# A selective scan over 28 rounds a unit: softplus moved to TensorE and ScalarE over two rounds, the unit's rounds written out

### What is the reference?

```python
dbl = einsum('bkdl,kcd->bkcl', xs, x_proj_W)              # xs: the image in four orders
dts, Bmat, Cmat = split(dbl, [R, R + N], axis=2)          # R = 4, N = 16 states
delta = softplus(einsum('bkrl,kdr->bkdl', dts, dt_W) + dt_b)
A = -exp(A_logs)
h = h * exp(delta * A) + (delta * u) * B                  # one step along l
y = einsum('bkdn,bkn->bkd', h, C)
```

### What does the change do?

z (the projection before softplus) and its first ScalarE functions run three rounds ahead, the rest of softplus two. The minimum and the sum on VectorE and two operations on GpSimd give way to seven TensorE matmuls against a diagonal (128 columns in, 448 out) and two more ScalarE operations. delta u moves from GpSimd to VectorE, and half of the scan input of group 2 from VectorE to GpSimd, for which each spread brings one more row of B (6 rows in place of 5). The two `sum_states` of a group become one of four matmuls. `keep` is issued ahead of the store. All 28 rounds of a unit are written out.

```diff
-            wb = sb("wb", [P, 2, 2 * NG + NK + 1, CH], scope=s)
+            wb = sb("wb", [P, 2, 2 * NG + NK + 2, CH], scope=s)
             def turns(eng, body):
                 with eng.Fori(0, UNITS) as u:
                     for i in range(K):
-                        body(Turn(u, i, 0))
-                        with eng.Fori(0, 2) as c2:
-                            for a in (1, 2):
-                                body(Turn(u, i, a, c2))
-                        for a in (5, 6):
+                        for a in range(NC):
                             body(Turn(u, i, a))
 # SyncE
-                        src = bc_dram[p:p + 1].rearrange("o (k j) l -> o j k l", j=NJ)[:, j, NK - 1:, :]
-                        sp.dma_start(at[:, BL:CN + NK, :], src.to_broadcast([DG, NK + 1, CH])).then_inc(w, 16)
+                        src = bc_dram[p:p + 1].rearrange("o (k j) l -> o j k l", j=NJ)[:, j, NK - 2:, :]
+                        sp.dma_start(at[:, BL:CN + NK, :], src.to_broadcast([DG, NK + 2, CH])).then_inc(w, 16)
 # TensorE
-                def sum_states(T, off, s):
-                    pe.wait_ge(p_s, done(PAIRS, T.t(off), s))
...
+                def sum_states(T, off, k):
+                    pe.wait_ge(p_s, done(PAIRS, T.t(off), 2 * k + 1))
+                    if k == 0:
+                        pe.wait_ge(yev, done(1, T.t(off - 1)))
+                    for g in range(NG):
+                        mm = pe.matmul(y_ps[g * DG:(g + 1) * DG, 0:CH], sum_n[:],
+                                       prod[:, (2 * k + g // 2) % 4, g % 2, :],
+                                       start=(k == 0), stop=(k == NK - 1), tile_position=(0, g * DG))
+                    mm.then_inc(y_mm, 1)
+                def prep_small(T, off):
+                    pe.wait_ge(dt_r, done(1, t))
+                    pe.wait_ge(dt_u, done(1, t - 1))
+                    pe.matmul(S, ident[:], da[:], start=True, stop=False)
+                    pe.matmul(S, ident[:], de[:], start=False, stop=False)
+                    pe.matmul(S, neg_ident[:], dq[:], start=False, stop=True).then_inc(dt_w, 1)
+                def prep_delta(T, off):
+                    pe.wait_ge(dt_ln, done(1, T.t(off)))
+                    pe.matmul(S, neg_log[:], ones[:, 0:1].to_broadcast([P, CH]), start=True, stop=False)
+                    pe.matmul(S, ident[:], dq[:], start=False, stop=False)
+                    pe.matmul(S, ident[:], dr[:], start=False, stop=False)
+                    pe.matmul(S, ident[:], da[:], start=False, stop=True).then_inc(dt_mm, 1)
                 def body(T):                     # TensorE's order in a round, after
+                    spread_b(T, 0, 1); prep_small(T, 2)
+                    sum_states(T, -1, 2); sum_states(T, -1, 3)
+                    spread_b(T, 0, 2); prep_delta(T, 2)
+                    # conv, first half, where T.i == 2
+                    sum_states(T, 0, 0); spread_b(T, 1, 0)
+                    # tail or conv, second half
+                    m_read(T); x_made(T); prep_z(T, 3)
+                    sum_states(T, 0, 1); prep_bc(T, 3)
 # ScalarE
+                def prep_far(T, off):
+                    act.activation(da[:], da[:], ACT.Relu, bias=two_log_small[:], scale=2.0).then_inc(dt_r, 1)
+                def prep_near(T, off):
+                    act.activation(da[:], S, ACT.Exp, bias=log_small[:], scale=-0.5).then_inc(dt_s, 1)
+                def prep_delta(T, off):
+                    act.wait_ge(dt_mm, done(1, t))
+                    act.copy(st[:, 0, :], S).then_inc(dt_d, 1)
 # GpSimd
+                def scan_input(T, n):            # n = 0, 1, 2: pairs 5, 6, 7
+                    k, half = (5 + n) // 2, (5 + n) % 2
...
                     product(T, 1)
                     scan_input(T, 1)
                     product(T, 2)
+                    scan_input(T, 2)
                     product(T, 3)
-                    prep_w(T, 2)
                     product(T, 4)
-                    prep_delta(T, 2)
-                    prep_du(T, 2)
                     product(T, 5)
 # VectorE
+                    g = NG if k < 2 else 2
-                    dve.tensor_tensor(state(k), wb[:, T.par(off), DU:DU + NG, :],
+                    dve.tensor_tensor(state(k)[:, 0:g, :], wb[:, T.par(off), DU:DU + g, :],
...
+                def prep_du(T, off):
+                    dve.wait_ge(dt_d, done(1, T.t(off)))
+                    dve.tensor_tensor(st[:, 1, :], S, inputs(T, off), ALU.mult).then_inc(dt_u, 1)
...
                     scan(T, 3)
-                    prep_min(T, 2)
+                    prep_du(T, 2)
                     scan(T, 4)
                     scan(T, 5)
-                    prep_sum(T, 2)
```

More of the change, by code:

```diff
@@ L16 @@
+import math
 from contextlib import ExitStack
@@ L187, in build @@
             dv_s = rated("dv_s", NK - 1)
-            dp_s = rated("dp_s", 2)
+            dp_s = rated("dp_s", 3)
             e_s = rated("e_s", PAIRS)
@@ L201, in build @@
             dt_over = rated("dt_over", 1)
-            dt_min = rated("dt_min", 1)
+            dt_r = rated("dt_r", 1)
+            dt_w = rated("dt_w", 1)
+            dt_s = rated("dt_s", 1)
             dt_ln = rated("dt_ln", 1)
-            dt_w = rated("dt_w", 1)
-            dt_q = rated("dt_q", 1)
-            dt_p = rated("dt_p", 1)
+            dt_mm = rated("dt_mm", 1)
             dt_d = rated("dt_d", 1)
@@ L641, in build @@
             dq = sb("dq", [P, CH], scope=s)
-            dw = sb("dw", [P, CH], scope=s)
+            de = sb("de", [P, CH], scope=s)
             sg = sb("sg", [P, CH], scope=s)
@@ L650, in build @@
             one_small = sb("one_small", [P, 1], scope=s)
+            log_small = sb("log_small", [P, 1], scope=s)
+            two_log_small = sb("two_log_small", [P, 1], scope=s)
+            neg_ident = sb("neg_ident", [P, P], scope=s)
+            neg_log = sb("neg_log", [P, P], scope=s)
             ex = s.enter_context(nc.psum_tensor("ex", [P, 2, 1024], F32))
@@ L653, in build, with __init__ @@
             m_ps = s.enter_context(nc.psum_tensor("m_ps", [P, 512], F32))
-            e_ps = s.enter_context(nc.psum_tensor("e_ps", [P, 512], F32))
+            s_ps = s.enter_context(nc.psum_tensor("s_ps", [P, 512], F32))
             d_ps = s.enter_context(nc.psum_tensor("d_ps", [P, 512], F32))
-            Y, M, E = y_ps[:, 0:CH], m_ps[:, 0:CH], e_ps[:, 0:CH]
+            Y, M, S = y_ps[:, 0:CH], m_ps[:, 0:CH], s_ps[:, 0:CH]
             block = s.enter_context(nc.Block())
-            DL, DU, BL, CN = 0, NG, 2 * NG, 2 * NG + 1
+            DL, DU, BL, CN = 0, NG, 2 * NG, 2 * NG + 2
             class Turn:
[L663 to L666, removed]
+                def __init__(self, u, i, a):
+                    self.u, self.i, self.c, self.n = u, i, a, i * NC + a
+                    self.last = a == NC - 1
                 def t(self, off=0):
-                    n = self.u * ROUNDS + (self.i * NC + self.a + off)
-                    return n if self.c2 is None else n + self.c2 * 2
+                    return self.u * ROUNDS + (self.n + off)
                 def half(self, off=0):
-                    n = self.u * (ROUNDS // 2) + (self.i * NC + self.a + off) // 2
-                    return n if self.c2 is None else n + self.c2
+                    return self.u * (ROUNDS // 2) + (self.n + off) // 2
                 def par(self, off=0):
-                    return (self.i * NC + self.a + off) % 2
+                    return (self.n + off) % 2
                 def q(self, off=0):
-                    if self.c2 is not None:
-                        return ORDER[self.i]
-                    return ORDER[(self.i + (self.a + off) // NC) % K]
+                    return ORDER[(self.n + off) // NC % K]
                 def chunk(self, off=0):
-                    if self.c2 is not None:
-                        return self.c + off
-                    return (self.a + off) % NC
+                    return (self.n + off) % NC
             def turns(eng, body):
@@ L764, in body @@
                     spread(T, 1)
-                    if T.i == 3 and T.a == 5:
+                    keep(T, 2)
+                    if T.i == 3 and T.c == 5:
                         sp.wait_ge(cv_mm, done(1, (T.u + 1) * NC + (NC - 1)))
@@ L769, in body @@
                         store_tail(v, T.u, T.c, T.par())
-                    keep(T, 2)
                 load_conv(0)
@@ L794, in spread_b @@
                               start=True, stop=True).then_inc(bb_mm, 1)
-                def sum_states(T, off, s):
-                    pe.wait_ge(p_s, done(PAIRS, T.t(off), s))
-                    if s < 2:
+                def sum_states(T, off, k):
+                    pe.wait_ge(p_s, done(PAIRS, T.t(off), 2 * k + 1))
+                    if k == 0:
                         pe.wait_ge(yev, done(1, T.t(off - 1)))
[L801 to L804, removed]
+                    for g in range(NG):
```

(144 more changed lines are left out.)

36 lines of the change are left out of this document (6 added, 30 removed).

### What did one profiled run look like?

One profiled execution on the slowest core, in us unless ns is written; L12 is line 12 of the kernel. 1 busy time (PEld: TensorE's weight loads), 2 busy tenths in 40 slices (PEclk: granted clock), 3 DMA queues, 4 the chain that ended last, 5 costly groups with the idle time before them and its releaser, 6 DMA issues. The chain is left out here.

```text
span 27421.7 us, 290943 instructions
## 1 busy us (share of the span) xinstructions
PE 21834.4 (80%) x55856; PEld 5999.8 (22%) x55856; DVE 23276.7 (85%) x15613; ACT 14845.8 (54%) x28754; POOL 20974.6 (76%) x12348
## 2 busy tenths in 40 slices
PE   9999999877777777777777777777777777777778
PEld 3444444311111111111111111111111111111113
DVE  4444444499999999999999999999999999999995
ACT  2222222366666666666666666666666666666665
POOL 0000000299999999999999999999999999999995
PEclk9999999877777777777767777777777777777778
DMA  0000000176766767667677676766767667676675
GB/s 17 21 18 14 14 14 15 47 152 150 151 150 150 151 150 151 151 150 151 150 151 150 150 152 149 151 151 150 151 149 151 151 150 151 150 151 150 151 151 134
DMA packets 1992044, 3400.92 MB, mean 124 GB/s; under 512 B 156984, under 2 KB 1981816, under 8 KB 1981952
## 3 DMA queue, kind: packets, MB, share of 16 engines
q1 hardware_dynamic: 1990656, 3386.61, 56.5%
HBM read 2842.64 MB, written 543.20 MB: 123 GB/s over the span
## 5 line engine op out<-in xcount | busy, mean ns | idle before, releaser
L1188 DVE TENSOR_TENSOR_SCAN hb<-ex,hb 128x898 f32<-128x898 f32 x7168 | 14304.8, 2017 | 2.9 <-issue 1.8
L1096 POOL TENSOR_TENSOR prod<-hb,wb 128x896 f32<-128x896 f32 x7168 | 13725.6, 1926 | 713.2 <-DVE hb L1188 477.0
L959 ACT ACTIVATE ex<-wb,A 128x448 f32<-128x448 f32 x14340 | 8557.9, 628 | 7318.0 <-DVE hb L1188 6767.0
L803 PE MATMUL y_ps<-prod,sum_n 128*32 128x448 f32 x28704 | 7894.7, 759 | 4321.8 <-POOL prod L1096 3700.3
L1196 DVE TENSOR_TENSOR hb<-wb,d_ps 128x1792 f32<-128x1792 f32 x2689 | 5388.3, 2004 | 356.9 <-DMA wb<-scratch_bc 178.6
L793 PE MATMUL d_ps<-bcs,sel_b 32*128 32x448 f32 x5378 | 3954.9, 826 | 958.9 <-DVE hb L1196 853.5
L547 POOL TENSOR_TENSOR xh<-xc,rs 128x448 f32<-128x448 f32 x112 | 142.5, 1294 | 5111.0 <-ACT rs L500 5111.0
L1106 POOL TENSOR_TENSOR hb<-wb 128x896 f32<-128x896 f32 x1792 | 3738.2, 2086 | 0.0
L803 PEld LDWEIGHTS y_ps<-prod,sum_n 128*32 128x32 f32 x28704 | 1058.7, 125 | 10088.9 <-POOL prod L1096 7268.7
L516 ACT ACTIVATE pex<-pp 112x448 f32<-112x448 f32 x1568 | 851.6, 543 | 3609.2 <-PE pp L384 3575.0
L584 DVE TENSOR_TENSOR acc<-acc,pex 112x448 f32<-112x448 f32 x1512 | 959.6, 635 | 2047.2 <-ACT pex L516 2037.2
(11 more groups left out here) (146 smaller groups left out, 17875.8 us busy)
## 6 DMA issues: line engine op xcount, KB each, us to landing
wb<-scratch_dl SPq DMA_DIRECT2D x3588, 448.0 KB, 7.5
wb<-scratch_bc SPq DMA_DIRECT2D x3588, 280.0 KB, 11.8
scratch_dl<-st SPq DMA_DIRECT2D x898, 448.0 KB, 2.7
scratch_bc<-bcs SPq DMA_DIRECT2D x898, 56.0 KB, 2.5
xc_pad<-scratch_xn SPq DMA_DIRECT2D x34, 841.0 KB, 17.5
xc_pad<-scratch_xn SPq DMA_DIRECT2D x34, 840.8 KB, 19.9
xg<-in_x SPq DMA_DIRECT2D x9, 3136.0 KB, 10.2
scratch_xn<-xnp SPq DMA_DIRECT2D x8, 3364.0 KB, 9.5
```

Of the source, the lines that this page charges most:

```text
L803: mm = pe.matmul(y_ps[g * DG:(g + 1) * DG, 0:CH], sum_n[:], prod[:, s % 4, i, :], start=(s < 2), stop=(s >= PAIRS - 2), tile_position=(0, ...
L959: ins = act.activation(ex[:, s % 2, 512 * i + 63 * (1 - i):512 * i + 63 * (1 - i) + CH], wb[:, T.par(off), DL + g, :], ACT.Exp, scale=A[:, ...
L1096: pool.tensor_tensor(prod[:, s % 4, :, :], state(k)[:, g:g + 2, :], wb[:, T.par(), CN + k:CN + k + 1, :].to_broadcast([P, 2, CH]), ALU.mult)\
L1188: dve.tensor_tensor_scan(o, a, o, 0.0, ALU.mult, ALU.add).then_inc(h_s, 1)
```

### How fast was the old version?

| | |
|---|---|
| time, median of 3 executions | 27426.45 us (27412.33 to 27431.14) |
| the profiled execution | 27423.58 us, span 27421.7 us |
| mean granted TensorE clock | 0.764 |
| busy share of the span: PE, DVE, ACT, POOL | 80%, 85%, 54%, 76% |
| bytes moved by DMA | 3400.92 MB, 124 GB/s over the span |

### What did the forecast say?

It took the chain from spread to spread, about 23 us, as the bound, with TensorE likely limiting convolving rounds. At 23.1 us a round, 1.03 us less over 896 rounds saves 920 us: 26500 us, range 25950 to 27350 us.

### Faster or slower?

The edit cost 6.0% of the run time.

The changed kernel takes 29058.31 us (median of 4, 29057.66 to 29060.97) against 27428.79 us: a ratio of 1.0595, 95% interval 1.0577 to 1.0613. It is 1630 us slower, where 920 us faster was forecast.

The account below looks back on a forecast made before the run.

Parts of the forecast that it names:

- Engine time: Scan stage: VectorE and GpSimd work falls to 21.8 us a round each; with VectorE's idle 0.7 us, 22.5 us a round.
- The ring of the spread: Scan stage: spread (some 16 us), input, last scan and last product before the next spread; about 23 us a round, 22 before.
- the extra row of B: In each spread of the scan stage: 8% more bytes, adding up to 1.2 us to the chain from spread to spread.
- the step that failed: TensorE's load in the scan stage: seven more matmuls, joined state sums; 21 to 27 us a round, least with a rising clock.
- the rounds that convolve: Seven rounds in 28 of the scan stage, with some 6 us more, expected to be the ones TensorE limits.
- The forecast's sentence on the other side: TensorE, in order at a low clock, delays sums and delta: 24.6 us rounds, 27850 us; chance of slower by over 0.2%: 0.15.
- The two rings: Scan stage: the chain from spread to spread, about 23 us a round, and TensorE's chain, 21 to 27 us.

### Why was the prediction wrong?

The main cause of the loss is the place of three matmuls. Softplus's first three matmuls stand, in TensorE's order, ahead of the two state sums of the round before. Their last operand comes from ScalarE at the end of a round (1.0 us of idle time before them), and they take 4.8 us a round themselves. In one round of the trace the finished products lay unsummed from 15041.7 and 15046.5 us until 15050.70, and GpSimd stood idle for 5.3 us. GpSimd may not overwrite them and waits 4.0 us a round, VectorE waits 2.9 us for y, and ScalarE, whose next softplus step needs the three matmuls, 3.2 us. With all seven softplus matmuls kept and the three put behind those sums, and with the other four and ScalarE's and VectorE's parts moved back to match, the kernel took 27617 us instead of 29058: 1441 of the 1630 us. With two of the three matmuls left out in the old place it took 28169 us. What was not taken apart is how much of the 1441 us is TensorE's order alone, and how much the later place of the work on ScalarE and VectorE.

The Trainium skill, "PSUM — Partial Sum Buffer", section "Engine vs sequencer instructions", says that matmuls start and complete in program order. The trace agrees: the sums ran at 15050.70 us, directly behind the three matmuls, with their last products ready since 15046.46.

- Engine time. The forecast gave VectorE and GpSimd 21.8 us a round each. They measured 22.0 and 21.8. This step held. That less work on both would allow rounds of 22.5 us was borne out in part: with the matmuls later and the rows of delta u left out of each spread (29% of its bytes), a round took 23.3 us and the kernel 26692 us.
- The ring of the spread: spread, first scan input, last scan, last product, next spread. Forecast "about 23 us" with up to 1.2 us for the extra row of B. With the matmuls put later it measured 23.7 us, 17.6 of it the spread, where a spread had taken 16.3 (15015.61 to VectorE's start at 15031.92); the mean round was 24.37. The mechanism was right and the size 0.7 us short. The step priced the extra row at up to 1.2 us, but the forecast did not weigh that against what the half scan input saves: with the half given back to VectorE and its row out of the spread, the kernel was 443 us faster.
- TensorE. This is the step that failed. The forecast judged TensorE by busy time, 21 to 27 us a round, and took the granted clock to be the question. It was busy 19.7 us of 25.94, its clock rose from 0.71 to 0.80, and the seven new matmuls took 8.6 us. It was idle a quarter of the time; what counted was which of its work stood in front of which. The sum had no term for finished products that wait behind the new matmuls: 4.0 us a round on GpSimd, 1.6 us of the round by the run with the matmuls put later. The forecast's sentence on the other side named this, "in order" and "holds up the sums", but priced it at 24.6 us a round and 27850 us, and tied it to a clock that stays low. Nor were the rounds that convolve the long ones: between 14000 and 16000 us they took 25.6 us in the mean, the others 26.1.
- The two rings were priced as if the longer one would set the round. Here they add: the spread holds ScalarE, ScalarE holds TensorE's projection of B and C, the three matmuls and the sums come behind it, and GpSimd, which has 22 us of its own work, is 5.3 us late and issues the following spread late. A round of 24.0 us was followed by one of 27.7, a mean of 25.8. That GpSimd's lateness and the spread ring meet in this way is read from the timeline; the runs show the two parts, not their sum.
- The rounds written out cost nothing: the kernel before with this alone took 27352 us against 27427.
- The store that overlaps the spread cost nothing either: held back until the spread had landed, the kernel took 29108 us.

The ledger in us a round: 23.3 with the matmuls later and the rows of delta u left out, 1.1 more for those bytes (24.37), 1.6 more for the matmuls' place (25.94). The kernel before took 24.13.

### What carries over to other kernels?

An engine that is idle a quarter of its time can still set the pace: before work is put on it, ask for each new instruction what it waits for, and which finished work stands behind it in that engine's order. Put operations with a late operand behind those whose operands are ready and whose results free a buffer. When a piece of work moves between engines, count the bytes that must move with it, and price them in the ring of the transfer, from issue to the point that lets the next one be issued, not against the mean DMA share, which was 0.70 before and after.

### What did the runs show of the hardware?

Joining two state sums of two matmuls into one of four, on four column groups of 32, took no longer than one of the two. In the kernel before, first line, four records (two matmuls, two passes) took as long as eight after, second line:

```profile
15025.06 0.95 PE L803 MATMUL y_ps<-prod,sum_n 128*32 128x448 f32 x4 [0.22 <-POOL prod L1096]
```

```profile
15030.03 0.96 PE L796 MATMUL y_ps<-prod,sum_n 128*32 128x448 f32 x8 [1.12 <-POOL prod L1127]
```

Both stood at the higher clock. The sums fell from 6573 / 746 = 8.8 to 2981 / 694 = 4.3 us a round, a part of it by the higher mean clock. The Trainium skill, "TensorE: Matmul & The Clock Gate", section "Part 3: Packing small matmuls — row/col tiling", says that small matmuls addressed to 32 by 32 tiles of the array run concurrently; the trace agrees, 8 records on four column groups in 0.96 us.

A matmul of 128 columns by 448 took 1.86 us at 15046.78, where the granted clock was 0.50 (the lower level, 1.2 GHz), and 0.92 us two matmuls later, with the clock at 1.00 from 15049.9 on. With two of the three matmuls left out the mean granted clock of the stretch was lower (0.75 instead of 0.80); with all of them put behind the sums it was higher (0.85).

A store of 504 KB issued in the middle of a spread of 3.1 MB did not make the spread land later (12.8 and 12.9 us for its last four transfers), while it itself took 6.4 us instead of 2.7.
